# Graph attention, two layers, one core: VectorE's evictions three slots behind TensorE's job, and the two combines of a unit side by side

**Profile.** The page is one execution under the profiler, slowest core; times in us unless marked ns, Lnnn a source line. Parts: engine busy times, 40 slices in busy tenths (PEclk is TensorE's granted clock), DMA queues, the critical chain, the costliest instruction groups (busy, mean ns, idle before and its releaser), DMA issues.

```text
span 3044.6 us, 143649 instructions
## 1 busy us (share of the span) xinstructions
PE 2552.2 (84%) x68140; PEld 2462.6 (81%) x68140; DVE 2329.4 (77%) x3350; ACT 2194.4 (72%) x1411; POOL 61.4 (2%) x92
## 2 busy tenths in 40 slices
PE   4698899887897879988799787897878988998985
PEld 3698788787897879977789787897778977897875
DVE  2577877777887788877787777887778778888875
ACT  1577678658786587866788657886678766997885
POOL 0000000000000000000000000000000000000000
PEclk9799999998999999999899898999989989999998
DMA  5732231004510044101440014400242000100110
GB/s 123 95 44 47 36 58 39 17 17 74 105 38 17 9 94 82 35 17 35 95 59 31 17 38 92 59 31 17 43 91 41 31 17 31 59 32 17 45 44 30
DMA packets 47420, 144.61 MB, mean 47 GB/s; under 512 B 4208, under 2 KB 5872, under 8 KB 38640
## 3 DMA queue, kind: packets, MB, share of 16 engines
q0 software_dynamic: 17408, 33.56, 12.4%
q1 hardware_dynamic: 29424, 101.86, 9.5%
HBM read 218.76 MB, written 17.30 MB: 78 GB/s over the span
## 4 chain that ended last, share of the span: by engine, by line
PE 42%; DVE 32%; ACT 12%; issue 12%; DMA 1%; SPq 0%; DVEq 0%; POOL 0%; ACTq 0%; POOLq 0%
PE bank L361 32%; DVE G L722 9%; ACT L L468 8%; PE bank L334 7%; DVE L L714 6%; DVE st L678 3%; ACT X L437 2%; DVE tt L640 2%; DVE V L613 2%; PE bank L347 1%; DVE M L557 1%; DVE X L705 1%; PE bank L326 1%; DVE X L673 1%; DVE tt L644 1%
## 5 line engine op out<-in xcount | busy, mean ns | idle before, releaser
L468 ACT ACTIVATE L<-sB,sd 128x2048 int8<-128x2048 f32 x1024 | 1981.9, 1995 | 288.0 <-PE bank L361 270.8
L361 PE MATMUL bank<-V,G 128*128 128x65 f16 x32768 | 1162.2, 197 | 277.6 <-DVE tt L644 128.8
L361 PEld LDWEIGHTS bank<-V,G 128*128 128x128 fp8e4 x32768 | 1108.0, 99 | 295.7 <-issue 169.1
L361 PE MATMUL bank<-V,L 128*128 128x65 f16 x32768 | 1142.1, 195 | 67.2 <-DVE tt L640 47.0
L361 PEld LDWEIGHTS bank<-V,L 128*128 128x128 fp8e4 x32768 | 1102.6, 99 | 89.8 <-issue 74.1
L714 DVE SCALAR_TENSOR_TENSOR L<-L,M 128x1024 int32<-128x1024 int32 x512 | 624.4, 1220 | 234.4 <-ACT L L468 229.5
L722 DVE SCALAR_TENSOR_TENSOR G<-M,L 128x1024 int32<-128x1024 int32 x512 | 623.7, 1218 | 0.0
L573 DVE TENSOR_TENSOR F<-bank,bx 128x256 f32<-128x256 f32 x256 | 108.1, 423 | 241.2 <-PE bank L334 241.0
L334 PE MATMUL bank<-Wx,XT 128*128 128x264 f32 x1024 | 270.5, 403 | 21.7 <-ACT XT L404 19.5
L404 ACT ACTIVATE XT<-bank 128x512 f32<-128x512 f32 x128 | 74.6, 595 | 255.8 <-PE bank L326 255.8
L334 PEld LDWEIGHTS bank<-Wx,XT 128*128 128x128 f32 x1024 | 182.9, 193 | 54.5 <-ACT XT L404 24.8
(11 more groups left out here) (65 smaller groups left out, 701.8 us busy)
## 6 DMA issues: line engine op xcount, KB each, us to landing
sB<-s_rows SPq DMA_DIRECT2D x64, 1024.0 KB, 4.9
stage<-in_adj_dram POOLq DMA_DIRECT2D x64, 512.0 KB, 8.7
X<-in_x_dram SPq DMA_DIRECT2D x8, 2048.0 KB, 11.3
out_dram<-X SPq DMA_DIRECT2D x8, 2048.0 KB, 11.8
s_rows<-sT SPq DMA_DIRECT2D x16, 32.0 KB, 1.8
X<-in_L_gnn_W_dram SPq DMA_DIRECT2D x2, 128.0 KB, 2.3
Wx<-in_L_gnn_W_dram SPq DMA_DIRECT2D x2, 128.0 KB, 2.2
bx<-in_L_gnn_b_dram SPq DMA_DIRECT2D x1, 128.0 KB, 3.2
```

The lines of the kernel that those rows point to most:

```text
L361: last = pe.matmul(o, weights(buf, slot, i, r), V[:, n % 2, t, 2 * q + part, :], start=t == 0 and i % PER_BANK == 0 and part == 0, stop=t ...
L468: last = act.activation(L8[:, slot % RING, :].bitcast(I8).rearrange("p (i r) -> p i r", r=2)[:, :, r], sB[:, n % 2, :], ACT.Sign, bias=sd[ ...
```

**Timings so far.**

| what | value |
|---|---|
| median of three runs | 3047.29 us |
| the profiled execution | 3046.39 us, span 3044.6 us |
| mean granted clock of TensorE | 0.944 |
| PE busy | 2552.2 us (84%) |
| VectorE (DVE) busy | 2329.4 us (77%) |
| ScalarE (ACT) busy | 2194.4 us (72%) |
| the chain that ended last | PE 42%, DVE 32%, ACT 12%, issue 12% |

**Task.**

```python
# x: (8, 2048, 256) f32, adj: (8, 2048, 2048) int32 of 0 and 1
# layer 0; c = 64 features per head
f = (einsum('bni,oi->bno', x, W) + b).reshape(B, N, H, c)
s_src, s_dst = einsum('bnhc,hc->bnh', f, a_src), einsum('bnhc,hc->bnh', f, a_dst)
logits = leaky_relu(s_src[:, :, None, :] + s_dst[:, None, :, :], 0.2)
probs = softmax(where(adj[..., None] == 1, logits, -9e15), axis=2)
x = layernorm(x + einsum('bijh,bjhc->bihc', probs, f).reshape(B, N, H * c))
# layer 1: the same with X @ W and its own a_src, a_dst, and elu() around the last einsum
x = layernorm(x + elu(einsum('bijh,bjhf->bihf', alpha, Wh)).reshape(B, N, H * F))
```

**Patch.** P and M evictions, and with them the tables' entries "max", "exponents" and "exp", stand one slot later. Within a slot they are sorted ahead of the two combines. The upper combine moves from the second to the first slot past a unit's end, right behind the lower combine. The code of the engines is unchanged; only the order of VectorE's program, and the place of ScalarE's "exp", differ.

```diff
-    LAG_DVE, LAG_ACT = 2, 3
+    LAG_DVE, LAG_ACT = 3, 3
...
         at = J * (n + 1)
         put(DVE_JOBS, at + 1, "lower", n)
-        put(DVE_JOBS, at + 2, "upper", n)
+        put(DVE_JOBS, at + 1, "upper", n)
         put(DVE_JOBS, at + 3, "divide", n)
...
     for jobs in DVE_JOBS.values():
-        jobs.sort(key=lambda job: 0 if job[0] in ("lower", "upper") else 1 if job[0] in "MP" else 2)
+        jobs.sort(key=lambda job: 0 if job[0] in "MP" else 1 if job[0] in ("lower", "upper") else 2)
```

**Forecast.** TensorE was taken as the engine to feed, busy 2552 of 3045 us. Gains of 100 (upper combine) and 35 (earlier masks) less 40 (crowded slots) made 95 us net, to 2952 us, range 2880 to 3040.

**After the run.** Change in run time: -4.2%.

The changed kernel takes 2914.55 us (median of four runs, 2909.43 to 2919.11), the kernel before 3047.06 us in the same comparison: 132.5 us less, a ratio of 0.9575 with an interval of 0.9558 to 0.9591. The profiled execution took 2912.82 us with a span of 2910.9 us and a mean granted clock of 0.956 (0.944 before).

What follows compares the result with a forecast made beforehand.

Steps and rivals of the forecast that it cites:

- the upper combine, side by side with the lower one, gives back 100 of its 128.8 us: At a unit's end, both combines finish while TensorE still has products to do; 100 of 128.8 us of waiting come back.
- VectorE's 370 us of idle time turn into earlier masks, of which TensorE gets 35 us: VectorE's idle time for projections and transposes mostly becomes earlier masks; TensorE regains 35 of 117.2 us waiting for G masks.
- crowded slots cost TensorE 40 us: Where three or four projections share a slot, the third waits for a later eviction: about 1 us in some 40 slots.
- The evictions' two terms: Later evictions: 35 us gained at TensorE's G masks through earlier masks, against 40 us lost in crowded slots.
- The way to the other side: Crowded slots cost 120 us, evictions ahead of the lower combine 20, VectorE returns 100: about 3085 us; slower by over 0.5%: 0.12.

**Why the prediction was right on the time and partly wrong on the reasons.**

The forecast was 2952 us, range 2880 to 3040, faster by 95 us. Measured: 2914.55 us, faster by 132.5 us. The direction and the range held; the gain was sized too low, and one of its sources was not seen.

**The main cause.** TensorE was starved at the G products, the upper mask's: it stood idle 277.6 us ahead of them before and 132.9 us after. Most of the fall is in the first slot of a unit, 132.0 to 13.4 us counted slot by slot in the traces. There VectorE and ScalarE held each other up (ScalarE stood 153.1 us for VectorE's exponents before, 53.0 us after), and the upper combine, for which TensorE waited 128.8 us, stood behind the masks that came late by it. The change opens this at three places, and their gains overlap. The upper combine next to the lower one gave 49.3 us alone; the maximum, exponents and exp one slot later gave 44.0 us alone; both together gave 109.8 of the 132.5 us; the evictions three slots behind and ahead of the combines brought the last 22.7 us. Taken out of the changed kernel one at a time, the combine's place costs 18.5 us, the evictions 22.7 us and the exponents' slot 37.9 us (gains against the kernel before; by the times themselves 17.2, 17.7 and 32.9 us).

**The step that the upper combine, side by side with the lower one, gives back 100 of its 128.8 us** was mis-sized. The wait went to nothing, but with that move alone the kernel gained 49.3 us, and TensorE's wait for G masks rose from 117.2 to 174.7 us. Six of the 55 waits, 7.8 to 9.3 us each and 54.3 us in all, were charged to the combine only because it stood behind masks that waited for ScalarE, which waited 11.6 us for the exponents. With the combine moved, six waits of 6.17 us for G masks took their place. With the exponents moved and the combine left where it was, the charge fell to 91.0 us.

**The step that VectorE's 370 us of idle time turn into earlier masks, of which TensorE gets 35 us.** The mechanism held, and so did the caution that only a small part reaches TensorE. VectorE's idle time for projections and transposes fell by 303.3 us to 66.9 us; 125.3 us of that came back as a wait for ScalarE's signs (229.5 to 354.8 us). With the evictions left at two slots and the rest changed, VectorE still stood 314.1 us for TensorE's jobs and the kernel took only 0.6% more than the changed one (2932.29 us against 2914.55). Between those two kernels TensorE's idle time ahead of G and L products fell by 48.6 us.

**The step that crowded slots cost TensorE 40 us.** The cost is there, and smaller. Between the same two kernels TensorE's wait for evictions of projections (VectorE's small write behind each, L575) rose from 2.2 to 27.7 us ahead of projections, 25.5 us, and stayed ahead of transposes (35.8 and 35.9 us). By the tables only 24 slots hold three or four projections; 41 slots hold some job of TensorE that waits for VectorE's eviction of a job of the same slot, and that is the number the term of some 40 slots fits. The evictions' two terms together were forecast at -5 us (35 less 40) and brought 22.7 us: 27.7 us too low.

**What was left out.** The same constant that sets the evictions' lag also moves the maximum (VectorE's and GpSimd's), the exponents and exp. The prediction never priced that, though the waits before had ScalarE standing 153.1 us for 16 exponents, some 10 us each. In the kernel before they stood, at layer-0 streams, behind the lower combine and ahead of two table loads and the next signs; a slot later VectorE reaches them in 3.0 us after ScalarE, and the layer norm's Ln and Exp go first. The wait fell to 53.0 us. This part alone is a gain of 44.0 us, and 37.9 us of the final one. That is close to the 37.5 us by which the forecast of 95 us fell short, but by luck: without it the other two parts gained 94.6 us together, yet not by the forecast's terms, since the combine gave less than its 100 us and the evictions more than their -5.

**The way to the other side** (each crowded slot costs 3 us, the lower combine is late, about 3085 us) did not come: the evictions' lag cost TensorE 25.5 us of waits for evictions, and TensorE's wait for the lower combine fell from 47.0 to 37.9 us, although the evictions stand ahead of it.

**The clock** helped a little. The granted mean rose from 0.944 to 0.956, and PE was busy 27.2 us less with the same instructions. A set of products behind a long wait ran at 0.50 of the clock (3.59 us for 64 products after a wait of 9.32 us, against 2.16 us at full clock), and waits of over 6 us ahead of G products fell from seven to two.

Left open: what the evictions would give alone, and whether the combine's place (18.5 us) or the evictions (22.7 us) are worth more at the end, since the two differ by less than is known of them.

**What to carry to other kernels.**

Before pricing a schedule constant, list every job whose place it sets, the small ones on other engines too: here VectorE's four operations of 0.2 us and ScalarE's one of 0.36 us, once for each of 15 streams, were worth more in the final kernel (37.9 us) than all the evictions that the change was named after (22.7 us). A wait is charged to the last link; follow the link back until an engine that was simply busy, and ask of each in-order engine what stands behind the operation it stops at. Where several moves feed the same starved engine, their gains overlap: take each out of the final kernel as well as putting it in alone.

**What the runs showed that was not expected.**

GpSimd's order matters although it is busy for only 2% of the span: with the exponents one slot earlier, its maximum (0.33 us) came late because it stood behind an adjacency load that waited for TensorE. Moving only that maximum in GpSimd's program, with VectorE's and ScalarE's unchanged, took the kernel from 2981.94 to 2947.49 us.

A ring of four buffers did not hide a stop of ScalarE of 9 to 13 us. With the exponents alone put back in the changed kernel, and GpSimd's maximum early enough, stops of 8.96 us still reached TensorE as waits of 6.17 us. In the kernel with the combine moved alone, a stop of 13.10 us did so too, and cost another 1.2 us by the clock (3.35 us for the next 64 products instead of 2.16).
